# Joining a graph network's output product with the next stage's normalisation and gate, and transposing an expert's second product

### What does this kernel compute?

```python
# _L1_gnn_ref ends with
return h @ fcW + fcb                      # h is 1250 x 1024, fcW 1024 x 512
...
x = x + _L1_gnn_ref(...)
x = x + _L1_ffn_ref(_layernorm(x, axis=-1)[None], ...)

def _L1_ffn_ref(x, gate_weight, w1, b1, w2, b2):
    k = Sx // num_experts * CAPACITY      # 1250 // 16 * 2 = 156
    logits = jnp.einsum('bsd,de->bse', x, gate_weight)
    affinity = jax.nn.softmax(logits, axis=-1).transpose(0, 2, 1)
    gating, index = jax.lax.top_k(affinity, k)
    x_in = jnp.take_along_axis(x[:, None, :, :], index[..., None], axis=2)
    h = jax.nn.gelu(jnp.einsum('bekd,edh->bekh', x_in, w1) + b1[None, :, None, :])
    x_e = jnp.einsum('bekh,ehd->bekd', h, w2) + b2[None, :, None, :]
    weighted = gating[..., None] * x_e
    ...                                   # scatter-add of weighted onto the chosen rows
```

### What does the change do?

The graph output is no longer a block that stores its result: it is part of the last stage (now `last_layers`). A tile is summed, its statistics are taken, it is normalised, transposed and multiplied with the gate weights while the next tiles' output products run; the accumulator has two buffers instead of four. The first four W1 are loaded at the stage's start, the first four W2 when the output products are done. The experts' second product is transposed (512 x rows), ScalarE adds b2 when it evicts, TensorE transposes back and VectorE applies the gate. b2 is loaded by partition instead of broadcast. Gathers run two experts further ahead. In `edges` the inner loop counts from 1 to `spread` instead of from `window + 1` to `end`, and TensorE reads one register less for each group.

```diff
                         window = row(v, g, 0, most=WINS - 1)
-                        end = row(v, g, 1, least=1, most=WINS)
-                        off = row(v, g, 2, least=-WINS)
+                        spread = row(v, g, 1, least=1, most=WINS)
+                        passed = row(v, g, 2)
...
-                        with v.If(end > window + 1):
-                            with v.Fori(window + 1, end) as t:
-                                further(t, t + off, g)
+                        with v.If(window + spread > window + 1):
+                            with v.Fori(1, spread) as t:
+                                further(nc.s_assert_within(window + t, ...), passed + t, g)
...
-                        window = row(pe, g, 0, most=WINS - 1)
-                        end = row(pe, g, 1, least=1, most=WINS)
-                        off = row(pe, g, 2, least=-WINS)
+                        spread = row(pe, g, 1, least=1, most=WINS)
+                        passed = row(pe, g, 2)
...
-                        with pe.If(end > window + 1):
-                            with pe.Fori(window + 1, end) as t:
-                                pe.wait_ge(to_more, t + off)
-                                pe.wait_ge(flushed_more, t + off)
+                        with pe.If(spread > 1):
+                            with pe.Fori(1, spread) as t:
+                                pe.wait_ge(to_more, passed + t)
+                                pe.wait_ge(flushed_more, passed + t)
...
-def graph_output(nc, xt, ws, bias, x, x_new):
...
-def chosen_experts(nc, queue, x, gate_w, w1, b1, w2, b2, rows_dram, out):
+def last_layers(nc, queue, g_a, g_b, x, fc_bias, gate_w, w1, b1, w2, b2, rows_dram, out):
...
# SyncE
+                sp.dma_start(xs, x.rearrange("(t p) d -> p t d", p=P)).then_inc(x_in, 16)
+                sp.dma_start(row[:], fc_bias.partition_broadcast(P)).then_inc(x_in, 16)
                 sp.dma_start(wg[:], gate_w.rearrange("(k p) e -> p k e", p=128)).then_inc(wg_in, 16)
+                for u in range(W):
+                    load_up(u, u)
+                for t in range(T):
+                    sp.wait_ge(summed, t + 1)
+                    sp.dma_start(out[t * P:(t + 1) * P, :], xs[:, t, :]).then_inc(stored, 16)
+                    sp.wait_ge(inp_ok, t + 1)
+                    sp.dma_start(rows_dram[t * P:(t + 1) * P, :], inp[:, t, :]).then_inc(stored, 16)
+                sp.wait_ge(made, T)
+                for u in range(W):
+                    load_down(u, u)
...
# VectorE
+                v.wait_ge(x_in, 32)
                 for t in range(T):
-                    norm.apply(inp[:, t, :], xs[:, t, :], t).then_inc(inp_ok, 1)
+                    nc.vector.tensor_tensor(xs[:, t, :], xs[:, t, :], row[:], ALU.add).then_inc(biased, 1)
+                for t in range(T):
+                    v.wait_ge(made, t + 1)
+                    v.wait_ge(biased, t + 1)
+                    nc.vector.tensor_tensor(xs[:, t, :], xs[:, t, :], psO[0:P, t % 2, :], ALU.add).then_inc(summed, 1)
+                    v.wait_ge(summed, t + 1)
+                    n = tick(nc.vector.bn_stats(stats[:, t, :], xs[:, t, :]))
+                    tick.wait(n)
+                    nc.vector.bn_aggr(mv[:, t, :], stats[:, t, :]).then_inc(stats_ok, 1)
+                    v.wait_ge(std_ok, t + 1)
+                    n = tick(nc.vector.reciprocal(rstd[:, t:t + 1], std[:, t:t + 1]))
+                    tick.wait(n)
+                    nc.vector.tensor_scalar(inp[:, t, :], xs[:, t, :], mv[:, t, 0:1], rstd[:, t:t + 1],
+                                            ALU.subtract, ALU.mult).then_inc(inp_ok, 1)
...
-                            nc.vector.tensor_tensor(yb[:, b, c, :], psY[0:CH, c, :], b2s[:, u, :], ALU.add).then_inc(yb_ok, 1)
...
-                            nc.vector.tensor_scalar(y[:, b, c, :], yb[:, b, c, :], gate[:, c, bass.ds(e, 1)], None,
+                            nc.vector.tensor_scalar(y[:, b, c, :], psB[0:CH, c, :], gate[:, c, bass.ds(e, 1)], None,
                                                     ALU.mult).then_inc(y_ok, 1)
...
# TensorE
+                output_rows(0)
+                pe.wait_ge(consts, 2)
+                pe.wait_ge(wg_in, 16)
+                for t in range(1, T):
+                    output_rows(t)          # waits for summed >= t - 1 from t = 2 on
+                    if t >= 2:
+                        logits(t - 2)
+                    turn_rows(t - 1)
+                logits(T - 2)
+                turn_rows(T - 1)
+                logits(T - 1)
...
+                    for m in range(KD):
+                        for k in range(KH):
+                            last = nc.tensor.matmul(psY[:, m // 2, (m % 2) * CAP_E:(m % 2 + 1) * CAP_E],
+                                                    w2s[:, u, k, m * 128:(m + 1) * 128], ht[:, b, k, :],
+                                                    start=k == 0, stop=k == KH - 1)
...
+                def rows_back(i, u, first):
...
+                        for m in range(KD):
+                            last = nc.tensor.transpose(psB[0:CH, c, m * 128:(m + 1) * 128],
+                                                       yt[:, b, m, c * CH:(c + 1) * CH], ident[:])
...
-                        for k in range(KH):
-                            last = nc.tensor.matmul(psY[0:CH, c, :], ht[:, b, k, c * CH:(c + 1) * CH], w2s[:, u, k, :],
-                                                    start=k == 0, stop=k == KH - 1)
...
# ScalarE
+                def outputs(i, u, first):
...
+                            last = nc.scalar.activation(yt[:, b, m, :], psY[:, k, (m % 2) * CAP_E:(m % 2 + 1) * CAP_E],
+                                                        ACT.Identity, bias=b2s[:, u, m:m + 1])
```

More of the change, by code:

```diff
@@ L300, in _ @@
                 tick.wait(n)
-                n_window = tick(nc.vector.tensor_scalar(tabi[:, 0:1], ext[:, 0:1], WIN_BITS, None, ALU.arith_shift_right))
+                tick(nc.vector.tensor_scalar(tabi[:, 0:1], ext[:, 0:1], WIN_BITS, None, ALU.arith_shift_right))
                 n = tick(nc.vector.tensor_tensor(span[:], ext[:, 1:2], ext[:, 0:1], ALU.subtract))
@@ L306, in _ @@
                 nc.vector.tensor_copy(length[:], span[:]).then_inc(len_ok, 1)
-                tick.wait(n_window)
-                n_window = tick(nc.vector.tensor_copy(tab[:, 0:1], tabi[:, 0:1]))
                 v.wait_ge(cum_mm, 1)
-                n = tick(nc.vector.tensor_copy(tab[:, 3:4], psN[0:G, :]))
-                tick.wait(n_window)
+                tick(nc.vector.tensor_scalar(tab[:, 1:2], length[:], 1.0, None, ALU.add))
+                n = tick(nc.vector.tensor_copy(tab[:, 2:3], psN[0:G, :]))
                 tick.wait(n)
[L313 to L316, removed]
+                n = tick(nc.vector.tensor_scalar(tab[:, 3:4], length[:], tab[:, 2:3], 1.0, ALU.add, ALU.add))
                 tick.wait(n)
@@ L663, in body @@
                             v.wait_ge(flushed, g)
-                        with v.If(end > window + 1):
-                            with v.Fori(window + 1, end) as t:
-                                further(t, t + off, g)
+                        with v.If(window + spread > window + 1):
+                            with v.Fori(1, spread) as t:
+                                further(nc.s_assert_within(
+                                    window + t, 1, WINS - 1, skip_runtime_bounds_check_because="window + spread - 1 "
+                                    "is the window of the group's largest receiver less its shift, below WINS"),
+                                        passed + t, g)
                         v.wait_ge(summed, g + 1)
@@ L2144, in graph_layers @@
-def graph_layers(nc, x, counts, w1, as1, ad1, b1, w2, as2, ad2, b2, fcw, fcb, sender_rows, receiver_rows, x_new):
+def graph_layers(nc, a, b, x, counts, w1, as1, ad1, b1, w2, as2, ad2, b2, fcw, sender_rows, receiver_rows):
     KL = HEADS * HC_GAT // 128
     DH = HEADS * HC_GAT
-    with (nc.sbuf_tensor("g_a", [128, KL * N], F32) as a, nc.sbuf_tensor("g_b", [128, KL * N], F32) as b,
-          nc.sbuf_tensor("g_cnt", [P, T, N], U16) as cnt, nc.sbuf_tensor("g_far", [P, T, N], BF16) as far,
+    with (nc.sbuf_tensor("g_cnt", [P, T, N], U16) as cnt, nc.sbuf_tensor("g_far", [P, T, N], BF16) as far,
@@ L2152, in graph_layers @@
           nc.sbuf_tensor("g_wa", [128, KL, 2, HEADS], F32) as wa):
-        def view(room, k, n, at=0):
-            return room[:, at:at + k * n].rearrange("p (k n) -> p k n", k=k)
         graph_setup(nc, x, counts, view(a, KD, N), cnt, far, w1, view(a, KD, DH, at=KD * N), as1, ad1, wa[:, 0:KD, :, :])
@@ L2162, in graph_layers, with view @@
                             b[:, KL * D:KL * D + HALF])
-        graph_output(nc, view(a, KL, N), view(b, KL, D), fcb, x, x_new)
-def chosen_experts(nc, queue, x, gate_w, w1, b1, w2, b2, rows_dram, out):
+def view(room, k, n, at=0):
+    return room[:, at:at + k * n].rearrange("p (k n) -> p k n", k=k)
```

(163 more changed lines are left out.)

### Where does the old version spend its time?

The page is one execution under the profiler, slowest core; times in us unless marked ns, Lnnn a source line. Parts: engine busy times, 40 slices in busy tenths (PEclk is TensorE's granted clock), DMA queues, the critical chain, the costliest instruction groups (busy, mean ns, idle before and its releaser), DMA issues. The chain is left out here.

```text
span 2599.3 us, 36092 instructions
## 1 busy us (share of the span) xinstructions
PE 2080.0 (80%) x10849; PEld 1284.4 (49%) x10850; DVE 1574.2 (61%) x2490; ACT 949.7 (37%) x1768; POOL 769.7 (30%) x707
## 2 busy tenths in 40 slices
PE   4888888888885564999976287999999999733997
PEld 1444444444442554777742233777345876332554
DVE  1289999999995168233338666776584774145211
ACT  3744444444441221455530122665004663010111
POOL 3166766767662000444454000000000000001333
PEclk7989898899887755899989588999999999856999
DMA  3555545445444330677644312100002001153884
GB/s 127 168 137 139 134 135 136 134 135 137 136 135 103 121 117 0 214 261 259 227 121 136 119 47 66 67 20 1 19 36 72 26 14 42 57 182 97 225 224 92
DMA packets 206221, 300.26 MB, mean 116 GB/s; under 512 B 114695, under 2 KB 126674, under 8 KB 202038
## 3 DMA queue, kind: packets, MB, share of 16 engines
q0 software_dynamic: 98272, 142.08, 19.5%
q1 hardware_dynamic: 107862, 157.06, 19.2%
HBM read 243.72 MB, written 54.96 MB: 115 GB/s over the span
## 5 line engine op out<-in xcount | busy, mean ns | idle before, releaser
L565 POOL DMA_INDIRECT p_s<-node_table,p_srci x320 | 460.4, 1439 | 146.1 <-issue 74.2
L1956 PE MATMUL g_psO<-g_h,g_ring 125*125 125x257 f32 x1600 | 373.1, 388 | 20.2 <-DVE g_ring L2088 10.9
L1956 PEld LDWEIGHTS g_psO<-g_h,g_ring 125*125 125x125 f32 x1600 | 297.2, 190 | 92.8 <-DVE g_stage L2082 26.5
L700 PE MATMUL p_psW<-e_w,p_hid 64*125 64x512 f32 x640 | 270.3, 665 | 74.9 <-ACT p_w L585 50.8
L585 ACT ACTIVATE p_w<-p_psW 125x512 f32<-125x512 f32 x320 | 188.9, 590 | 360.4 <-PE p_psW L700 272.7
L708 PE MATMUL p_psM<-p_msg,p_to 125*32 125x384 f32 x648 | 281.8, 589 | 30.9 <-DVE p_msg L627 19.4
L627 DVE TENSOR_TENSOR p_msg<-p_w,p_s 125x1536 f32<-125x1536 f32 x160 | 273.5, 1750 | 0.0
L712 PE MATMUL p_psM<-p_msg,p_to 125*32 125x256 f32 x648 | 242.3, 462 | 0.0
L711 PE MATMUL p_psM<-p_msg,p_to 125*32 125x256 f32 x648 | 233.8, 449 | 0.0
L710 PE MATMUL p_psM<-p_msg,p_to 125*32 125x256 f32 x648 | 218.6, 471 | 0.0
L590 ACT ACTIVATE p_of<-e_node_ids,e_rise 125x314 bf16<-125x314 f16 x320 | 177.1, 554 | 8.8 <-PE p_psC L717 6.9
(11 more groups left out here) (342 smaller groups left out, 3748.7 us busy)
## 6 DMA issues: line engine op xcount, KB each, us to landing
p_ring<-in_L_ffn_weights SPq DMA_DIRECT2D x32, 1025.0 KB
slot_rows<-p_y POOLq DMA_DIRECT2D x70, 256.0 KB
p_w1s<-in_L_ffn_w SPq DMA_DIRECT2D x16, 1024.0 KB
p_w2s<-in_L_ffn_w SPq DMA_DIRECT2D x16, 1024.0 KB
hidden<-p_h SPq DMA_DIRECT2D x40, 250.0 KB, 3.2
p_hid<-hidden SPq DMA_DIRECT2D x160, 62.5 KB
g_rb<-receiver_rows SPq DMA_DIRECT2D x16, 610.4 KB
p_x<-x SPq DMA_DIRECT2D x3, 2500.0 KB
```

Of the source, the lines that this page charges most:

```text
L565: pool.indirect_dma_start(s[:, b, c, :, :].rearrange("p k u -> p (k u)"), None, node_table, bass.IndirectOffsetOnAxis(ap=srci[:, b, c:c + ...
L700: nc.tensor.matmul(psW[c % 2][0:P, :], hid[part, b, c // 2, :], w4[part, :], start=True, stop=True)\
L1956: last = nc.tensor.matmul(psO[0:P, j, 0:HW], ring[:, i % RING, j * P:(j + 1) * P], h[:, s, hd, :], start=s == 0, stop=s == T - 1)
```

### What were the times without the change?

| | |
|---|---|
| median of three runs | 2605.75 us |
| the profiled execution, its time | 2601.14 us |
| its span in the profile | 2599.3 us |
| TensorE matmul busy | 2080.0 us (80%) |
| VectorE busy | 1574.2 us (61%) |
| ScalarE busy | 949.7 us (37%) |
| GpSimd busy | 769.7 us (30%) |
| mean granted TensorE clock | 0.873 of full speed |
| window 2200 to 2250 us: TensorE busy, clock | 48.35 us, 1.00 |
| window 2250 to 2300 us: TensorE busy, clock | 12.37 us, 0.61 |
| window 2350 to 2400 us: TensorE busy, clock | 16.68 us, 0.59 |
| window 2450 to 2500 us: TensorE busy, clock | 46.59 us, 1.00 |
| window 2450 to 2500 us: DMA busy share, rate | 0.84, 229 GB/s |

### Faster or slower?

The kernel now needs 2.7% less time.

The median fell from 2607.36 us to 2536.62 us (2534.18 to 2539.48, four runs each); the ratio is 0.9729 with a 95% interval of [0.9705, 0.9754]. The change is 70.7 us faster, against the 41 us of the forecast's sum.

A forecast was written before the change was run, and what follows sets the result against it. The prediction took a serial handover after the graph output, then TensorE at about 12.4 us an expert, as the limits. Handover 24 + second product 20 - longer tail 3 = 41 us faster gave 2564 us, range 2536 to 2586.

The forecast's parts named there:

- the neutral edge loop: In the edge loop, the new register handling was counted as zero gain or loss.
- The handover: Between graph output and gate products: removing store, 22.29 us read-back and separate normalisation ends gate products near 2297 us, 24 earlier.
- its first sum: In the joined stage: needs the whole x and ten bias additions, so it comes 31 us after the stage's begin.
- the last tile's chain: At the end of the joined stage: 6 us after eight tiles of about 8.6 us.
- The second product: In the expert loop: transposed, it saves 1.7 us an expert, 27 us for sixteen, of which only 20 were taken.
- The longer tail: After the last expert's second product: the longer tail costs 3 us.
- the expert loop's period: In the expert loop: TensorE bounds it at about 12.4 us an expert.
- A term read in the wrong direction: In the expert loop: the scatter already waits 42.3 us for its predecessors' landing, one reason to take only 20 us.
- The slower end that the forecast named: Edge loop registers cost 0.6 us in each of 80 groups, weight transfers hold experts at 12.4 us: 2630 us; slower 0.03.

### Why was the prediction right on the direction and the range, and short on the size?

The forecast was 2564 us with a range of 2536 to 2586 us. The median of 2536.62 us lies inside it by 0.6 us, and two of the four executions (2534.18 and 2534.26 us) lie outside: that the range held was luck.

**The main cause.** The gain of 70.7 us has three parts, measured one upon another; each range below spans what the medians and the ratios give. Joining the graph output with normalisation and gate gives 28 to 32 us (that change alone, with the neutral edge loop, took 2583.45 us against 2611.42). Issuing the gathers two experts earlier, here called the longer lead, gives another 13 to 17 us (2566.49 us). Transposing the second product gives the rest, 26 to 30 us (2536.62 us). The transposition needs the longer lead: with the old lead the new product took 2691.15 us. The longer lead was not tried without the joining. The traces place 63 us of the gain: the stretch from the last eviction of the attention to the end of the gate products went from 136.9 to 110.7 us, and the expert loop with its tail from 221.3 to 184.1 us. The rest of the 70.7 us is a difference between executions that one profiled execution of each kernel does not place; its cause stays open.

**The handover was sized rightly.** The forecast took 24 us: store, 22.29 us of reading back and the separate normalisation go away, the first sum waits for x, then eight tiles of 8.6 us. In the trace the gate products end at 2296.3 us, where 2297 was forecast. The stage began 2 us earlier than forecast, its first sum ended about 34.5 us after that (2223.1 against 2188.6) instead of 31, a tile took 8.12 us instead of 8.6, and the last tile's chain about 8.3 us instead of 6. That these four errors cancel to within a microsecond is luck; the mechanism is the forecast one. The forecast also had TensorE wait for the first sum after two tiles. It waited 18.1 us after one tile already, for the gate weights, whose load had been issued behind those of x and the bias. That cost the chain nothing that the trace shows: it runs through the load of the bias, the ten additions and the first sum, and TensorE had finished its second tile 0.30 us before the first normalised tile was there. TensorE's granted clock was 0.50, the lower of its two levels, between 2204 and 2216 us, while it waited, and 1.00 from 2222 us on.

**The second product was sized rightly, and then cut without reason.** The forecast worked out 1.7 us an expert for the transposed product, 27 us in all, and put down 20 because DMA was busy 0.84 of the time. Measured: 6.88 us became 4.24 us and 0.87 us for the transposition back, so 1.77 us less an expert. DMA set no limit at the speed of before: the loop after runs at a DMA share of 1.01 and 277 GB/s, where before it had 229 GB/s, and TensorE does not wait. Here a busy share below one told how much the loop asked for, not how much it could get. Whether anything is left at 1.01, for a still shorter product, was not tried. The longer tail, taken as 3 us, measured 3.6: from the end of the last second product to the end of the span it is 21.9 us instead of 18.3.

**The step that failed is the expert loop's period.** The forecast said that TensorE bounds the loop at about 12.4 us an expert, and gave the gathers' longer lead no term at all. TensorE's own work, by the durations that the forecast itself used (0.54 + 4.28 + 6.88 us), was 11.70 us. What held the loop above it was a ring: an expert's output, its scatter, the gather that GpSimd issues behind that scatter, 8.2 to 8.8 us until the gathered rows land, and TensorE's transposition of them. With the old product and the longer lead an expert took 11.70 us, and the kernel 2566.49 us against 2583.45 us with the old lead. TensorE waited 16.7 us in all for gathered rows before and 7.2 us after; those 7.2 us are the wait for the first rows, which both kernels have, and before lost 9.6 us more in six rounds of the loop. In one of the six the wait cost more than its length: the first product behind it took 5.96 instead of 4.28 us, with a granted clock of 0.75 in the stretch 2519.3 to 2526.0 us of before and 1.00 behind it. The loop with its tail fell by 37.2 us where 20 - 3 = 17 were forecast; the 13 to 17 us of the lead and the 7 us cut from the product are about that gap.

**A term read in the wrong direction.** The forecast read GpSimd's 42.3 us of waiting for the landing of the scatter before as a brake on a faster loop. After, these waits are 3.5 us. But with the old product and the longer lead they rose to 62.2 us while the kernel was 17 us faster than with the old product and the old lead: GpSimd's idle time was not on the path, its queue order was.

**The slower end that the forecast named** (0.6 us a group in the edge loop and a loop held by weight transfers) happened in neither half: the edge loop alone took 2610.68 us (ratio 0.9998), and the weights did not hold the loop. The real danger was another one: an output that comes one turn later lengthens the same ring. With the new product and the old lead the kernel took 2691.15 us, and an expert 22.4 us in the round that was read out.

**What the clock adds.** In that run, with the new product and the old lead, TensorE stood still for two thirds of a stretch of 15.6 us in one round and then had a mean granted clock of 0.60 over the next 8.4 us. Transposing the gathered rows and the first product behind such waits took 6.6 to 8.2 us instead of 4.8. The Trainium skill, page "TensorE: Matmul & The Clock Gate", section "HAM oscillation — how this bites in real kernels", says that a loop in which a long enough wait for a transfer comes in every step drops to the lower clock and pays for the climb each time; this run agrees, with 0.75 as the mean clock of its whole loop against 0.94 in the kernel after.

### What carries over to other kernels?

Before costing a faster product in a pipelined loop, follow one buffer round its ring: from the output through every queue that it shares to the load that refills the first stage; if the ring is as long as the lead allows, the ring and not the product sets the pace, and an added step in the ring can lose more than the product wins (here 2691.15 against 2536.62 us). A gather that is issued behind a scatter on the same queue, as here, inherits the scatter's wait, so the lead must be counted in issue order, not in buffers. A DMA busy share of 0.84 was no reason here to discount a gain: first ask whether anything waits for a transfer that could not have been issued earlier.

### What did the hardware show that was not expected?

- Gathers of 78 rows of 2 KB took 3.0 to 3.2 us to land when DMA moved 101 to 124 GB/s in all, and 7.8 to 9.3 us beside the weight streams (253 to 268 GB/s in three such stretches), in the same loop of the runs with the shorter lead.
- In a loop that asked for more, the same sixteen DMA engines went from 229 to 277 GB/s, at shares of 0.86 and 1.01.
- The second product in the form 78 rows x 512 took 6.88 us, in the form 512 x 156 rows 4.24 us, for the same multiplications. The first is 16 matrix instructions of 512 columns, the second 32 of 156, so a column took 0.84 and 0.85 ns: the time followed the columns, which are fewer where all 128 output partitions are used instead of 78.
- The gate weights, 32 KB, kept TensorE waiting for 18.1 us. Their load was issued 13.9 us after the stage's begin, as the issue of the bias load, next behind the 2.5 MB of x, took 13.60 us. Before, the issue next behind a load of x took 13.30 and 13.24 us in the two stages that have one.
- A wait of 1.1 to 2.1 us for gathered rows was followed by a first product of 5.96 instead of 4.28 us in one of six rounds of before, and in four of six with the joining alone.
